# Cross-attention and a feed-forward in 4-bit blocks on eight cores: queries stacked on chip, maxima from the high halves, fp32 products behind

## The chip, the cores and the metric

The kernel runs on the 8 cores of one Trainium2 chip. The batch of 32 is split, 4 to a core, and the cores exchange nothing. The metric is the device time in microseconds of the slowest core.

## What is computed

For each of 32 batches `x` is 100 x 256 and the context 361 x 256; the context is key and value at once, in 16 heads of width 16. Cut to what matters:

```python
scores = einsum('bhqd,bhkd->bhqk', heads(layernorm(x)), heads(ctx)) + mask
att = relu((softmax(scores) @ heads(ctx)) @ wo.T + wo_b)
x = x + att
def fp4(t):                      # blocks of 16 along the last dimension
    scale = max(abs(block)) / 6  # at least 1e-12
    return nearest_of(0, .5, 1, 1.5, 2, 3, 4, 6)(block / scale) * scale
xq = fp4(layernorm(x))
h = silu(xq @ fp4(w_gate).T) * (xq @ fp4(w_up).T)     # inner width 704
x = x + fp4(h) @ fp4(w_down).T
```

The scores need more than fp16, so keys and queries are each split into an fp16 high and an fp16 low half; high x high + low x high + high x low is summed. The mask is zero in this run, and a flag computed on chip chooses the code for that case.

## The kernel before, in words

Each engine has its own program with semaphore waits, and the order of every program is written out by hand: the lists of calls at the end of each block (`sync` from L292, `gpsimd` from L438, `scalar` from L600, `vector` from L876, `tensor` from L1240). An engine that waits holds up all that stands behind it in its list.

Attention of a batch b, on TensorE unless said otherwise:

1. `turn_queries` (L1050) transposes the normalized queries; ScalarE (`high_queries`, L526) and VectorE (`low_queries`, L747) write the fp16 halves, which go to HBM (`spill_queries`) and come back as rows of `query_stack` (`stack_queries`, L274). Keys are cast by ScalarE (`high_keys`), their low half is made on GpSimd (`low_keys`, L376), and both go out and come back as `key_stack` (`spill_keys`, `stack_keys`, L249). `key_stack` has room for three batches.
2. `max_scores` (L1183): for each of 16 heads a product of 361 columns into one of three banks; VectorE's `read_max` (L759) takes the maximum of each row. For b = 0 the product takes the high halves alone (32 rows, L1204), for the others the 96 stacked rows (L1199), so it waits for the stacks.
3. `turn_max` transposes the 16 maxima; clamped to fp16 they become row 97 of the query stack by a DMA (`stack_max`), against a row of ones in the key stack, so that `scores` (L1209, 12 units of two products, L1230) comes out with the maximum subtracted. ScalarE takes the exponentials (L546).
4. `attend` (L1115, 3 a batch) multiplies by the values and a column of ones; `sum_rows`, `turn_reciprocals` (L1087) and VectorE's `normalize_att` (L772) divide by the sums, on the transposed side; `project` (L1099) multiplies by wo; `middle` (L775) adds x and takes the moments.

The three weights are quantized beside this: VectorE block maxima (L784) and reciprocals, GpSimd ratio (L385), ScalarE three passes that build a rounding constant (`w_magic`, L553), GpSimd or VectorE `w_round`, VectorE `w_grid` (L802), GpSimd two products with the high and the low bits of the scale (`w_parts`, L411), and TensorE and ScalarE transpose and copy both parts (`turn_weights`, `w_copy`; 24 turns). x and h go the same way in small (L808, L814, L821, L834, L426, L435), and both are split in a high and a low fp32r part, so that `gate_up` and `down` sum three fp32r products (`split_product`, L1132) for each fp32 one. A unit u is half of the 704 inner columns of one batch: 8 units, PSUM banks for two of them.

A PE branch on the mask flag (L1427) stands ahead of all products of the attention.

## Time and profile before

| | us |
|---|---|
| median of 3 runs (143.76 to 146.86) | 145.03 |
| span of the profiled execution, slowest core | 142.0 |
| spans of the 8 cores | 134.7 to 142.0 |
| PE busy | 102.6 |
| VectorE busy | 95.5 |
| ScalarE busy | 73.0 |
| GpSimd busy | 70.8 |

The profile is of one execution, on its slowest core; the page gives that execution's time as its span alone, 142.0 us, which is 3.0 under the median of the timed runs. A busy share counts an instruction from its start to its end, and ends overlap the next start, so that a pitch read from a merged line of the timeline is shorter than a mean duration.

### The profile page before, as it was taken

The page shows a single profiled execution, that of the slowest core. Times are in us where ns is not written, and L with a number is a line of the kernel's source. Part 1 is how long each engine was busy: PE and PEld are TensorE (multiplying, and loading weights), DVE is VectorE, ACT ScalarE, POOL GpSimd, SP SyncE. Part 2 cuts the span into 40 slices and gives each one's busy share as a digit, 9 for nine tenths or more (in the row PEclk, how much of TensorE's full clock was granted, in tenths as well). Part 3 has the DMA queues.
Part 4 walks back from the last instruction along what each step waited for, and adds up shares of the span by engine and source line. Part 5 has one row for each costly group of instructions (what it writes and reads, how often), then busy time and mean ns, then how long its engine had stood idle before and what let it go on. Part 6 is the DMA issues. An engine that isn't in the chain of part 4 may idle for free.

```text
span 142.0 us, 2766 instructions; the slowest of 8 cores (134.7 to 142.0 us)
## 1 busy us (share of the span) xinstructions
PE 102.6 (72%) x1021; PEld 77.7 (55%) x1021; DVE 95.5 (67%) x208; ACT 73.0 (51%) x145; POOL 70.8 (50%) x85
## 2 busy tenths in 40 slices
PE   0002367500797279999999799999998997798992
PEld 0001122100354248778777377677997887797781
DVE  2516689950697016573649998818899989999921
ACT  3046349294085034554434889795683456644310
POOL 3032972993049980009408301200977868999500
PEclk9999999999999999999999999999999999999999
DMA  2999687889268992348103000000000000000110
GB/s 67 260 317 332 206 245 175 185 188 197 78 153 126 192 239 85 136 125 162 24 0 123 0 5 0 1 5 0 5 2 5 0 0 5 0 5 7 30 49 29
DMA packets 11999, 13.35 MB, mean 94 GB/s; under 512 B 4104, under 2 KB 10448, under 8 KB 11984
## 3 DMA queue, kind: packets, MB, share of 16 engines
q1 hardware_dynamic: 11984, 13.14, 37.2%
q8 instruction: 10, 0.16, 0.5%
q14 instruction: 5, 0.04, 0.1%
HBM read 10.40 MB, written 2.71 MB: 92 GB/s over the span
## 4 chain that ended last, share of the span: by engine, by line
PE 33%; DMA 24%; DVE 16%; issue 8%; SPq 6%; POOL 5%; ACT 5%; ACTq 0%; POOLq 0%
DMA key_stack<-key_rows 10%; DMA key_t<-in_keys_t 7%; PE psum L1136 6%; PE psum L1230 5%; PE psum L1128 5%; PE psum L1199 5%; DMA query_rows<-q_lo 4%; DMA key_rows<-k_lo 4%; PE psum L1076 3%; DVE w_raw L808 3%; PE psum L1105 3%; DVE w_g L814 3%; SPq L249 2%; PE psum L1084 2%; DVE neg_max L759 2%
## 5 line engine op out<-in xcount | busy, mean ns | idle before, releaser
L759 DVE TENSOR_REDUCE neg_max<-psum 100x1 f32<-100x361 f32 x64 | 30.5, 521 | 19.6 <-PE psum L1199 18.0
L546 ACT ACTIVATE probs<-psum 128x400 f32<-128x400 f32 (+1 forms) x48 | 22.7, 505 | 17.5 <-PE psum L1230 17.1
L1199 PE MATMUL psum<-key_stack,query_stack 96*100 96x361 f16 x48 | 19.6, 457 | 10.5 <-DMA key_stack<-key_rows 9.7
L1230 PE MATMUL psum<-query_stack,key_stack 97*128 97x200 f16 (+1 forms) x96 | 18.1, 301 | 0.9 <-ACT probs L546 0.4
L418 POOL TENSOR_TENSOR w_part_hi<-w_g,w_top 128x1536 fp32r<-128x1536 f32 (+1 forms) x3 | 8.2, 2738 | 18.6 <-DVE w_g L802 18.6
L1199 PEld LDWEIGHTS psum<-key_stack,query_stack 96*100 96x100 f16 x48 | 7.5, 166 | 15.0 <-DMA key_stack<-key_rows 10.4
L1128 PE MATMUL psum<-probs,val_ones 128*17 128x100 f32 (+1 forms) x384 | 12.5, 280 | 3.5 <-issue 3.5
L1230 PEld LDWEIGHTS psum<-query_stack,key_stack 97*128 97x128 f16 (+1 forms) x96 | 10.7, 130 | 6.2 <-issue 2.1
L1128 PEld LDWEIGHTS psum<-probs,val_ones 128*17 128x17 f32 (+1 forms) x384 | 9.3, 108 | 5.4 <-issue 4.4
L1204 PE MATMUL psum<-k_hi,q_hi 32*100 32x361 f16 x16 | 7.1, 527 | 6.3 <-issue 4.5
L1136 PE MATMUL psum<-wgu_hi,x_hi 128*100 128x352 f32 x32 | 10.9, 340 | 0.0
L1136 PE MATMUL psum<-wgu_lo,x_hi 128*100 128x352 f32 x32 | 10.3, 323 | 0.0
L1136 PE MATMUL psum<-wgu_hi,x_lo 128*100 128x352 f32 x32 | 10.3, 323 | 0.0
L385 POOL TENSOR_TENSOR w_raw<-w_raw,w_inv 128x1536 f32<-128x1536 f32 (+1 forms) x3 | 8.2, 2733 | 2.2 <-DVE w_inv L788 2.2
L426 POOL TENSOR_TENSOR x_ratio<-x_val,x_inv 100x256 f32<-100x256 f32 x4 | 2.5, 624 | 12.2 <-DVE x_inv L834 12.2
L1105 PE MATMUL psum<-wo_t,att_raw 128*100 128x256 f32 x32 | 8.2, 402 | 0.0
L418 POOL TENSOR_TENSOR w_part_lo<-w_g,w_scale 128x1536 fp32r<-128x1536 f32 (+1 forms) x3 | 8.2, 2739 | 0.0
L568 ACT CAST wgu_hi<-psum 128x512 fp32r<-128x512 f32 (+1 forms) x8 | 3.6, 455 | 8.9 <-PE psum L1076 8.7
L1048 PE MATMUL psum<-ident,mask_sum 100*1 100x100 f32 x1 | 0.3, 324 | 10.8 <-ACT w_g L597 10.8
L1204 PEld LDWEIGHTS psum<-k_hi,q_hi 32*100 32x100 f16 x16 | 2.3, 162 | 10.3 <-DVE neg_max L759 5.3
L435 POOL TENSOR_TENSOR w_g<-w_g,h_scale 100x352 f32<-100x352 f32 x8 | 6.5, 814 | 2.7 <-DVE w_g L814 2.7
L1076 PE MATMUL psum<-ident_r,w_part_lo 128*128 128x128 f32 (+2 forms) x36 | 6.8, 295 | 1.3 <-ACT wd_lo L568 0.8
(106 smaller groups left out, 263.2 us busy)
## 6 DMA issues: line engine op xcount, KB each, us to landing
key_stack<-key_rows SPq DMA_DIRECT2D x12, 180.5 KB, 5.1
val_ones<-in_values SPq DMA_DIRECT2D x4, 408.0 KB, 5.7
key_t<-in_keys_t SPq DMA_DIRECT2D x4, 361.0 KB, 9.5
query_stack<-query_rows SPq DMA_DIRECT2D x12, 100.0 KB, 4.0
w_raw<-in_w_gate SPq DMA_DIRECT2D x1, 768.0 KB, 9.6
w_raw<-in_w_up SPq DMA_DIRECT2D x1, 768.0 KB, 11.3
key_rows<-k_hi SPq DMA_DIRECT2D x4, 180.5 KB, 5.2
key_rows<-k_lo SPq DMA_DIRECT2D x4, 180.5 KB, 5.8
```

Source lines behind the costliest of these rows:

```text
L385: nc.gpsimd.tensor_tensor(by_block(w_raw[i][:, :]), by_block(w_raw[i][:, :]), per_block(w_inv[i][:, :], P, w_n[i]), ALU.mult).then_inc(s[" ...
L418: nc.gpsimd.tensor_tensor(by_block(w_part[k][:, 0:w_n[i]]), by_block(w_g[i][:, :]), per_block((w_top, w_low)[k][i][:, :], P, w_n[i]), ALU. ...
L435: nc.gpsimd.tensor_tensor(by_block(deq[k][i][:, :]), by_block(grid[k][i][:, :]), per_block(scale[k][i][:, :], S, widths[k]), ALU.mult).the ...
L546: nc.scalar.activation(probs[kt][0:rows, j, :, :].rearrange("p g q -> p (g q)"), psum[0:rows, SCORE + n % 2, 0:GS * S], ACT.Exp).then_inc( ...
L759: nc.vector.tensor_reduce(neg_max[b % 2][:, h:h + 1], psum[0:S, MAXB + (H * b + h) % MAX_BANKS, 0:L], AX.X, ALU.max, negate=True).then_inc ...
L1076: last = nc.tensor.transpose(turn_bank(rows, BANK).bitcast(F32R)[:, col:col + cols], src, ident_r[0:cols, 0:cols])
L1105: last = nc.tensor.matmul(proj_bank, att[b][:, g, :], wo_t[:, g, :], start=(g == 0), stop=(g == GS - 1))
L1128: last = nc.tensor.matmul(att_bank[PAIR * j:PAIR * j + VW, g * S:(g + 1) * S], val_ones[b][0:rows, kt, h * VW:(h + 1) * VW], probs[kt][0:r ...
L1136: product = nc.tensor.matmul(dst, lhs(l, k), rhs(r, k), start=(first and i == 0), stop=(last and i == len(terms) - 1))
L1199: last = nc.tensor.matmul(dst, query_stack[0:SPLIT_ROWS, b % STACKS, a, c, :], key_stack[0:SPLIT_ROWS, b % STACKS, a, :], start=True, stop ...
L1204: last = nc.tensor.matmul(dst, q_hi[0][rows, half, c, :], k_hi[0][rows, half, :], start=True, stop=not masked)
L1230: last = nc.tensor.matmul(dst, key_stack[0:used, b % STACKS, a, n0:n0 + rows], query_stack[0:used, b % STACKS, a, :, :].rearrange("p c q - ...
```

## The change

The kernel is largely rewritten with the same stages:

- Queries are no longer sent through HBM. ScalarE writes them in token rows, high and low, in padded tiles (`high_pairs`, `high_queries`; GpSimd `low_queries`); fp16 transposes on TensorE (`turn_high`, 4 a batch; `turn_stack`, 16 a batch) and ScalarE copies (`copy_high`, `copy_stack`) make the operands. Tiles that need zeros are cleared by VectorE at the start.
- The maxima of all batches come from the high halves alone (32 rows), so no stack is waited for; VectorE adds the mask and takes the maximum in one two-source instruction with an accumulated output. The maximum goes as row 97 against a row of -1. The stacks have room for all four batches.
- 36 zero products of 256 columns are issued at the start, and two zero products ahead of each maximum of batch 0, one ahead of each of batch 1.
- The attention is turned back into token rows (`turn_att`), normalized there, and turned again (`turn_out`); `project` has three products in place of four.
- Weights, x and h are not split: one dequantizing pass (`w_dequantize`), 12 turns and copies in place of 24, fp32 products in `gate_up` and `down`. ScalarE's `w_magic` has one pass in place of three; rounding and grid are two-source VectorE instructions with a scalar, for all three weights.
- The branch on the flag now stands behind the thirteenth maximum of batch 0, and the first x, key and mask of the batch are loaded ahead of the rest. All orders are written anew.

Its core:

```diff
+            def high_pairs(b):
+                act.wait_ge(x_loaded[b], 16)
+                act.wait_ge(s["q_shift"], b + 1)
+                if b < 2:
+                    act.wait_ge(s["zeroed"], 2)
+                else:
+                    act.wait_ge(s["high_turned"], b - 1)
+                src = x_in[:, b, :].rearrange("s (a c n) -> s a c n", c=2, n=DH)
+                for c, dst in enumerate(in_pairs(b % 2)):
+                    nc.scalar.activation(dst, src[:, :, c, :], ACT.Identity, bias=q_shift[:, b:b + 1], scale=q_rstd[:, b:b + 1]).then_inc(s["q_paired"], 1)
...
+            def high_queries(b):
+                act.wait_ge(x_loaded[b], 16)
+                act.wait_ge(s["q_shift"], b + 1)
+                if b < 2:
+                    act.wait_ge(s["zeroed"], 4)
+                else:
+                    act.wait_ge(s["stack_turned"], 2 * (b - 1))
+                src = x_in[:, b, :].rearrange("s (a c n) -> s a c n", c=2, n=DH)
+                for c in range(2):
+                    dst = queries[b % 2][:, c::2, 0:LOW].rearrange("s a (t n) -> s a t n", t=2)[:, :, :, DH * c:DH * (c + 1)]
+                    nc.scalar.activation(dst, src[:, :, c, :].unsqueeze(2).broadcast_to([S, PAIRS, 2, DH]), ACT.Identity,
+                                         bias=q_shift[:, b:b + 1], scale=q_rstd[:, b:b + 1]).then_inc(s["q_high"], 1)
...
+            def copy_stack(b, half):
+                act.wait_ge(s["stack_turned"], 2 * b + half + 1)
+                if b >= 2:
+                    act.wait_ge(s["scores_ready"], UNITS * (b - 1))
+                dst = q_stack[b % 2][:, PAIRS * half:PAIRS * (half + 1), :]
+                nc.scalar.copy(dst.rearrange("p h q -> p (h q)"), stack_turn).then_inc(s["stack_copied"], 1)
...
+            def low_queries(b):
+                pool.wait_ge(s["q_normed"], b + 1)
+                pool.wait_ge(s["q_high"], 2 * (b + 1))
+                for c in range(2):
+                    nc.gpsimd.tensor_tensor(in_stack(b % 2, LOW, c), q_norm[:, b, :].rearrange("s (a c n) -> s a c n", c=2, n=DH)[:, :, c, :],
+                                            in_stack(b % 2, 0, c), ALU.subtract).then_inc(s["q_low"], 1)
...
+            def w_dequantize(i):
+                pool.wait_ge(s["w_gridded"], i + 1)
+                pool.wait_ge(s["w_scaled"], i + 1)
+                nc.gpsimd.tensor_tensor(by_block(w_raw[i][:, :]), by_block(w_g[i][:, :]), per_block(w_scale[i][:, :], P, w_n[i]),
+                                        ALU.mult).then_inc(s["w_dequantized"], 1)
...
-            def w_round(i):
-                pool.wait_ge(s["w_magic"], i + 1)
-                nc.gpsimd.tensor_tensor(w_raw[i][:, :], w_raw[i][:, :], w_g[i][:, :], ALU.add).then_inc(s["w_rounded"], 1)
...
-            def w_parts(i, k):
-                pool.wait_ge(s["w_split"], i + 1)
-                pool.wait_ge(s["w_gridded"], i + 1)
-                if i:
-                    pool.wait_ge(s["w_turned"], TURN0[i - 1] + (k + 1) * len(TURNS[i - 1]) // 2)
-                nc.gpsimd.tensor_tensor(by_block(w_part[k][:, 0:w_n[i]]), by_block(w_g[i][:, :]), per_block((w_top, w_low)[k][i][:, :], P, w_n[i]),
-                                        ALU.mult).then_inc(s["w_parts"], 1)
...
             def w_magic(i):
                 act.wait_ge(s["w_ratioed"], i + 1)
                 if i == 0:
                     act.wait_ge(s["mask_summed"], 1)
-                nc.scalar.activation(w_g[i][:, :], w_raw[i][:, :], ACT.Abs, scale=ROUND).then_inc(s["w_abs"], 1)
-                act.wait_ge(s["w_abs"], i + 1)
-                act.wait_ge(s["cleared"], 6)
-                nc.scalar.activation(w_g[i][:, :], w_g[i][:, :], ACT.Relu, bias=minus_least[:, :]).then_inc(s["w_above"], 1)
-                act.wait_ge(s["w_above"], i + 1)
-                nc.scalar.activation(w_g[i][:, :], w_g[i][:, :], ACT.Identity, bias=least[:, :]).then_inc(s["w_magic"], 1)
+                nc.scalar.activation(w_g[i][:, :], w_raw[i][:, :], ACT.Abs, scale=ROUND).then_inc(s["w_magic"], 1)
...
+            def constants():
+                nc.vector.memset(blank[:, :], 0.0).then_inc(s["blanked"], 1)
+                for tile in (*q_pairs, *queries):
+                    nc.vector.memset(tile[:, :, :], 0.0).then_inc(s["zeroed"], 1)
+                nc.vector.memset(att_bank, 1.0).then_inc(s["att_cleared"], 1)
...
+            def read_max(b, h):
+                if h == 0:
+                    dve.wait_ge(mask_loaded[b], 16)
+                dve.wait_ge(s["max_ready"], H * b + h + 1)
+                i = (H * b + h) % MAX_BANKS
+                nc.vector.tensor_tensor_reduce(sifted[i][:, :], psum[0:S, MAXB + i, 0:L], mask_t[:, b, :], 1.0, LOWEST,
+                                               ALU.add, ALU.max, maxima_of[b][:, h:h + 1]).then_inc(s["max_read"], 1)
...
-            def read_max(b, h):
-                if h == 0 and b >= 2:
-                    dve.wait_ge(s["nm_turned"], b - 1)
-                dve.wait_ge(s["max_ready"], H * b + h + 1)
-                nc.vector.tensor_reduce(neg_max[b % 2][:, h:h + 1], psum[0:S, MAXB + (H * b + h) % MAX_BANKS, 0:L], AX.X, ALU.max,
-                                        negate=True).then_inc(s["max_read"], 1)
...
+            def normalize_att(b):
+                dve.wait_ge(s["sums_recip"], b + 1)
...
+                nc.vector.tensor_tensor(by_block(att[b % 2][:, :]), psum[0:S, TURN, :].rearrange("q (h d) -> q h d", d=PAIR)[:, :, 0:DH],
+                                        per_block(att_rec[b % 2][:, :], S, D), ALU.mult).then_inc(s["att_normed"], 1)
...
             def w_round(i):
                 dve.wait_ge(s["w_magic"], i + 1)
-                nc.vector.tensor_tensor(w_raw[i][:, :], w_raw[i][:, :], w_g[i][:, :], ALU.add).then_inc(s["w_rounded_last"], 1)
+                nc.vector.scalar_tensor_tensor(w_raw[i][:, :], w_g[i][:, :], LEAST, w_raw[i][:, :], ALU.max, ALU.add).then_inc(s["w_rounded"], 1)
...
             def w_grid(i):
-                if i < PIECES - 1:
-                    dve.wait_ge(s["w_rounded"], i + 1)
-                else:
-                    dve.wait_ge(s["w_rounded_last"], 1)
-                nc.vector.tensor_tensor(w_g[i][:, :], w_g[i][:, :], w_raw[i][:, :], ALU.subtract).then_inc(s["w_gridded"], 1)
...
+            def warm(n):
+                pe.wait_ge(s["blanked"], 1)
+                for _ in range(n):
+                    nc.tensor.matmul(psum[:, SCORE, 0:256], blank[:, 0:P], blank[:, 0:256], start=True, stop=True)
...
+            def turn_high(b, after=None):
...
+                for k in range(HALVES):
+                    for c in range(2):
+                        g = 2 * k + c
+                        last = nc.tensor.transpose(high_turn[:, g * S:(g + 1) * S], q_pairs[b % 2][:, c, k * P:(k + 1) * P], ident16[0:S, 0:S])
+                last.then_inc(s["high_turned"], 1)
...
+            def turn_stack(b, half):
...
+                for n in range(PAIRS):
+                    last = nc.tensor.transpose(stack_turn[:, n * S:(n + 1) * S], queries[b % 2][:, PAIRS * half + n, :], ident16[0:S, 0:S])
+                last.then_inc(s["stack_turned"], 1)
...
+            def max_scores(b, h, fill=0):
+                n = H * b + h
+                k, j, c = h // (2 * JS), h // 2 % JS, h % 2
+                if h == 0:
+                    pe.wait_ge(s["k_high"], b + 1)
+                    pe.wait_ge(s["high_copied"], b + 1)
+                if n >= MAX_BANKS:
+                    pe.wait_ge(s["max_read"], n - MAX_BANKS + 1)
+                dst = psum[0:S, MAXB + n % MAX_BANKS, 0:L]
+                for _ in range(fill):
+                    nc.tensor.matmul(dst, blank[:, 0:S], blank[:, :], start=True, stop=True)
+                rows = slice(PAIR * j, PAIR * (j + 1))
+                nc.tensor.matmul(dst, q_high_t[b % 2][rows, 2 * k + c, :], k_hi[b][rows, k, :], start=True, stop=True).then_inc(s["max_ready"], 1)
...
+            def turn_att(b, after):
                 pe.wait_ge(s["att_copied"], b + 1)
+                wait_turn_bank(after)
                 for g in range(GS):
-                    last = nc.tensor.matmul(sum_bank[:, JS * g:JS * g + JS], att_raw[b][:, g, :], ident[:, DH::PAIR], start=True, stop=True)
-                last.then_inc(s["sums_ready"], 1)
...
+            def turn_out(b, after):
+                pe.wait_ge(s["att_normed"], b + 1)
+                wait_turn_bank(after)
+                for k in range(HALVES):
+                    last = nc.tensor.transpose(out_turn[:, k * S:(k + 1) * S], att[b % 2][:, k * P:(k + 1) * P], ident[0:S, 0:S])
+                last.then_inc(s["out_turned"], 1)
...
             def project(b, after):
                 if b == 0:
                     pe.wait_ge(wo_loaded, 16)
-                pe.wait_ge(s["att_normed"], b + 1)
+                    pe.wait_ge(bias_loaded, 16)
+                pe.wait_ge(s["out_copied"], b + 1)
                 wait_turn_bank(after)
-                for g in range(GS):
-                    last = nc.tensor.matmul(proj_bank, att[b][:, g, :], wo_t[:, g, :], start=(g == 0), stop=(g == GS - 1))
+                nc.tensor.matmul(proj_bank, ones[0:1, :], bias[:, :], start=True, stop=False)
+                for k in range(HALVES):
+                    last = nc.tensor.matmul(proj_bank, att_t[b % 2][:, k, :], wo_t[:, k, :], start=False, stop=(k == HALVES - 1))
                 last.then_inc(s["projected"], 1)
...
-            def split_product(dst, lhs, rhs, steps, first=True, last=True):
-                terms = [(l, r, k) for k in steps for l, r in ((0, 0), (0, 1), (1, 0))]
-                for i, (l, r, k) in enumerate(terms):
-                    product = nc.tensor.matmul(dst, lhs(l, k), rhs(r, k), start=(first and i == 0), stop=(last and i == len(terms) - 1))
-                return product
...
+                    for k in range(HALVES):
+                        last = nc.tensor.matmul(dst[u % len(SETS)], x_t[b % slots["x"]][:, k, :], wgu[:, k, cols], start=(k == 0), stop=(k == HALVES - 1))
+                    last.then_inc(s[done], 1)
...
+            warm(36)
+            turn_high(0)
+            max_scores(0, 0, 2)
+            max_scores(0, 1, 2)
+            turn_high(1, after=("maxima", 0))
+            max_scores(0, 2, 2)
+            turn_stack(0, 0)
...
+            sum_flag()
...
+            max_scores(0, 12, 2)
             pe.wait_ge(s["mask_flagged"], 1)
             flagged = nc.tensor.value_load(mask_flag[0:1, 0:1], min_val=0, max_val=1)
-            with nc.tensor.If(flagged > 0):
-                attend_and_feed(True)
+            with nc.tensor.If(flagged < 1):
+                behind_flag(False)
```

The new order of TensorE has the 16 maxima of batches 0 and 1 ahead of every score, four of batch 2, and then scores(0), scores(1) between the maxima of batches 2 and 3. `turn_max(2)` and `turn_max(3)` stand behind the last maximum, scores(2) and scores(3) behind these, and `gate_up(0)` behind scores(3). On VectorE the passes over the weights stand between the maxima: three `w_maxima`, `w_round(0)` in batch 1; `w_grid(0)` and two inversions in batch 2; `w_round(1)`, `w_grid(1)` in batch 3.

## Rows read from the trace of the kernel before

**Rows 1.** Cores: span and mean granted TensorE clock of each core.

```profile
core 1: 140.7 us, clock 0.915
...
core 2: 142.0 us, clock 1.000
```

**Rows 2.** Busy time of each engine by stretches of 10 us, slowest core.

```profile
core 2: us, PE busy (x) PEld busy (x) DVE busy (x) ACT busy (x) POOL busy (x), PEclk, DMA share, GB/s
...
30.00:40.00 10.00, 3.51 (x12) 1.86 (x13) 3.69 (x8) 3.76 (x4) 3.13 (x3) 1.00 0.70 157
...
60.00:70.00 10.00, 10.00 (x101) 7.79 (x101) 5.70 (x10) 4.35 (x10) 5.57 (x2) 1.00 0.55 117
...
120.00:130.00 10.00, 8.41 (x66) 7.89 (x63) 9.65 (x24) 5.55 (x14) 9.34 (x16) 1.00 0.02 3
```

**Rows 3.** Timeline of the start: deviation of queries, mask flag, first products, paced maxima.

```profile
7.86 1.05 POOL L368 TENSOR_TENSOR q_rstd<-q_rstd,neg_half 100x4 f32<-100x4 f32 x1
...
11.48 0.14 DVE L874 TENSOR_SCALAR mask_flag<-mask_any 1x1 int32<-1x1 f32 x1
...
16.68 0.80 PE L1204 MATMUL psum<-k_hi,q_hi 32*100 32x361 f16 x2 [4.52 <-issue]
...
24.96 2.72 DVE L759 TENSOR_REDUCE neg_max<-psum 100x1 f32<-100x361 f32 x6
```

**Rows 4.** Timeline: products of the maxima that waited for transfers, and their reader.

```profile
36.04 0.84 PE L1199 MATMUL psum<-key_stack,query_stack 96*100 96x361 f16 x2 [8.65 <-DMA key_stack<-key_rows]
...
53.01 0.54 PE L1199 MATMUL psum<-key_stack,query_stack 96*100 96x361 f16 x1 [1.02 <-DMA key_stack<-key_rows]
```

**Rows 5.** Groups of instructions by line and form: VectorE, ScalarE, GpSimd.

```profile
L759 DVE TENSOR_REDUCE neg_max<-psum 100x1 f32<-100x361 f32 x64 | 30.5, 521 | 19.6 <-PE psum L1199 18.0 <-PE psum L1204 1.2
...
L847 DVE TENSOR_TENSOR w_raw<-w_raw,psum 100x352 f32<-100x352 f32 x8 | 3.8, 488 | 0.0
...
L814 DVE SCALAR_TENSOR_TENSOR x_grid<-x_grid,x_ratio 100x256 f32<-100x256 f32 x4 | 1.7, 419 | 0.1
...
L802 DVE TENSOR_TENSOR w_g<-w_g,w_raw 128x1536 f32<-128x1536 f32 x2 | 3.5, 1742 | 0.0
...
L862 DVE MEMSET psum<- 128x400 f32 x1 | 0.4, 392 | 0.9 <-PEq L1467 0.9
...
L516 ACT ACTIVATE q_norm<-x_in,q_shift,q_rstd 100x256 f32<-100x256 f32 x4 | 2.4, 595 | 0.0
...
L546 ACT ACTIVATE probs<-psum 128x400 f32<-128x400 f32 x32 | 15.2, 506 | 12.9 <-PE psum L1230 12.6
...
L418 POOL TENSOR_TENSOR w_part_hi<-w_g,w_top 128x1536 fp32r<-128x1536 f32 x2 | 5.6, 2807 | 18.6 <-DVE w_g L802 18.6
```

**Rows 6.** Timeline of TensorE before and after 73 us: the same products.

```profile
69.80 0.81 PE L1199 MATMUL psum<-key_stack,query_stack 96*100 96x361 f16 x2
...
71.04 2.50 PE L1105 MATMUL psum<-wo_t,att_raw 128*100 128x256 f32 x8
...
84.98 0.55 PE L1230 MATMUL psum<-query_stack,key_stack 97*105 97x200 f16 x4
...
85.36 0.63 PE L1199 MATMUL psum<-key_stack,query_stack 96*100 96x361 f16 x3
...
85.97 1.94 PE L1105 MATMUL psum<-wo_t,att_raw 128*100 128x256 f32 x8
...
90.93 0.88 PE L1128 MATMUL psum<-probs,val_ones 128*17 128x100 f32 x32
```

**Rows 7.** Timeline of the end: gate and up products, GpSimd beside VectorE, result.

```profile
119.06 0.32 PE L1136 MATMUL psum<-wgu_hi,x_hi 128*100 128x352 f32 x1
...
119.39 0.32 PE L1136 MATMUL psum<-wgu_hi,x_lo 128*100 128x352 f32 x1
...
128.56 1.08 DVE L814 SCALAR_TENSOR_TENSOR w_g<-w_g,w_raw 100x352 f32<-100x352 f32 x1
...
139.37 0.42 DVE L858 TENSOR_TENSOR q_norm<-psum,x_mid 100x256 f32<-100x256 f32 x1 [1.79 <-PE psum L1136]
```

1433 lines of the change are left out of this document (660 added, 773 removed).

## The prediction

> **What bounds the kernel now.** I read the cores first: core 2 is the slowest and its granted clock is 1.00 to the end, while core 1 has 0.915 [rows 1]; nothing in this execution is put down to a lower clock. Then the busy times by stretches of 10 us: no engine bounds the whole. In 30 to 40 us all are idle for more than half, in 60 to 70 PE is busy for all of it, in 120 to 130 VectorE is, for 9.65 of 10 [rows 2]. So there are three stages, and I read a timeline for each.
>
> *Start and stacks, 0 to 53 us.* The first product of the maxima starts at 16.68; the flag that the branch waits for was written at 11.62 [rows 3]. From there VectorE paces the maxima, six in 2.72 us, or 0.453 us each [rows 3]. The maxima of batch 1 wait for the stacks (TensorE idle for 8.65 us up to 36.04), and those of batch 2 again to 53.01 [rows 4]. The group of the maxima has 30.5 us of work and 19.6 us of idle time ahead of it, 18.0 of it for products of the stacked kind [rows 5].
>
> *53 to 100 us.* PE is full. The same product of 361 columns comes every 0.30 us at 69.8 (two in 0.81, the second one's end being late) and every 0.15 us at 85.4 (three in 0.63): 1.2 and 2.4 GHz, with 1.00 granted in the stretch tables throughout [rows 2, 6]. The change comes between the projection at 71.0, eight records in 2.50, and what follows it; the next projection takes 1.94 [rows 6]. Busy time alone had not brought it up: the stretch 60 to 70 was full [rows 2].
>
> *The end, 100 to 142.* VectorE, TensorE and GpSimd hand 8 units of the feed-forward round. VectorE works nearly all the time, and where GpSimd is busy a two-source pass over SBUF is stretched (1.08 us for w_g of 352 columns) [rows 7]. The last result ends at 139.79, the span at 142.0: 2.2 us for the store [rows 1, 7].
>
> **The change, in a sum.** I follow it through VectorE up to the last maximum, through ScalarE for the exponentials of batches 2 and 3, and through TensorE from there.
>
> (a) *Start, 16.7 to 11.1 us.* VectorE begins at 0.9, the idle time ahead of its memset [rows 5], and clears 361 + 2x512 + 2x1552 + 400 = 4889 columns at 0.392/400 us [rows 5]: 4.8 us, to 5.7. Two statistics of x[0] (a 256-wide pass is 0.42 [rows 5], with the small one 0.7) end at 6.4; GpSimd's power is 1.05 for four columns [rows 3], with its neighbours 1.5, to 7.9. ScalarE writes two pairs (half as wide as the 0.595 pass, 0.45 each), two high tiles and the normalized x (0.6 each, from 0.595) and the copy (0.5, from the 400-wide exponential), 3.2 in all [rows 5]: first maximum at 11.1. The keys are loaded second, no longer behind mask and weight, and the branch is not in front. The 36 zero products lie in this wait.
>
> (b) *One maximum.* The new instruction has no row: PSUM and SBUF in, a 361-wide tile out and an accumulator out. From below it is the reduction's pitch, 0.453 [rows 3], since the product of a PSUM and an SBUF tile of 352 columns takes 0.488 from start to end as against 0.521 [rows 5]. From above I take a second pass over the row, 0.90. It is nearest to the first, plus a read-out of the accumulator that has to wait for the pass to end: I take 0.60. GpSimd does not hold it up, as only one source is in SBUF. TensorE in front has three products of 0.15 for a maximum of batch 0 at 2.4 GHz [rows 6], 0.45, so the zero products are hidden; at 1.2 GHz they would be 0.90 and set the pace.
>
> (c) *Batch 0, to 24.0.* First reading at 11.4; 16 x 0.60 = 9.6. The branch costs at most the 5.0 us from the flag to the first product [rows 3] and at least nothing; it stands behind the 13th product, and behind it on TensorE are the last three maxima, turn_stack(1, 1), and so all of VectorE's list; three banks are filled in front of it (1.8), so 3.2 is left on VectorE. ScalarE's copies of both batches' stacks end at about the same time, so the two share this wait. I take 3.0; if the branch were free about 2 would stay for ScalarE.
>
> (d) *Batch 1, to 41.8.* 16 x 0.60 = 9.6, four passes over weights of 1.7 (three block maxima, one rounding, by the 1.74 of w_g, two-source) = 6.9 [rows 5], an inversion and the clamp 1.3: 17.8. At 41 us the stacks are long there, so the scores of batch 0 start about as late as before, but with 36 maxima done, not 22.
>
> At the rounding a rule of the Trainium skill speaks against the change. The row: a two-source pass with a scalar over two fp32 tiles in SBUF, 100x256, takes 0.419 us [rows 5], no more than a plain one. The Trainium skill (Vector Engine (DVE) Microarchitecture Reference, section 7, Points that are easy to get wrong) says that such a pass with two sources in SBUF that are not bf16 has half the throughput; by it five such passes on this path would cost 1.6 us more each, 8 us. The trace does not agree with it, so I give it no more than 1 in 100, inside the slower rival.
>
> (e) *Batches 2 and 3, to 71.5.* 32 x 0.60 = 19.2; three passes of 1.74 = 5.2 [rows 5]; two inversions, two clamps, reciprocal, normalizing, middle(0) and the maxima and inversion of x(0), 5.3 by small rows of 0.2 to 0.5: 29.7. TensorE beside it at 2.4 GHz: 24 units of scores (four records in 0.45, 0.22 a unit) 5.4, five attends of 0.82, 28 maxima of 0.155, 12 turns and the small rest 5: 19 us [rows 6], hidden. ScalarE's 24 exponentials of 0.506 are 12.1 [rows 5], with stack copies and two one-pass constants 20, hidden.
>
> (f) *Scores of batches 2 and 3, to 93.* They stand behind turn_max(2), so nothing of them is hidden by the maxima. 2 us for the row of the maximum; then ScalarE: 24 x 0.506 = 12.1 [rows 5], and copies of weights, attention, outputs and x, constants and table load 7.4. TensorE's 16 us lie beside it.
>
> (g) *Feed-forward, to 132.7.* An fp32 product has two records here: eight records of 256 columns in 1.94 [rows 6], less the end of the last, 1.73, so 0.433 a product and 0.595 for 352 columns. The fp32r product of 352 comes every 0.16 (two starts 0.33 apart, 119.06 and 119.39 [rows 7]), three of them 0.48. So the unsplit product is dearer on TensorE: 32 x 0.595 = 19.1 and 24 x 0.433 = 10.4, where it was 15.4 and about 9.4. With weight turns 1.4 and attend, turns and projection 5.3 TensorE has 36.2. VectorE loses the two low passes and has 26. I add 3.5 for what waits: 39.7.
>
> (h) Result 0.4 and store 2.2 [rows 7]: span 135.3. Off the path go GpSimd's two w_parts a weight (2.8 each [rows 5]), two ScalarE passes a weight and 12 copies. The profiled execution has a span of 142.0, the median of the runs is 145.03, 3.0 above; 135.3 + 3.0 = 138.3, and I say **138.5**. Against before: 5.6 at the start, 18 of waiting for stacks [rows 5], some 9 of the lower clock (about half of the 20 us from 53 to 73); paid back are 56 x 0.147, 8, for the maxima, 3 for the branch, 5 for fp32, and some 10 because the scores of the last two batches run with no maxima beside them.
>
> **Rivals.**
>
> *Slower: the new maximum costs VectorE two passes.* All 64 stand in its queue, 16 of them partly under the branch, so 0.1 us is 5.6 us. At 0.90 it gives 138.5 + 17 = 155. It is level with before at 0.60 + 6.5/56 = 0.72. For: two fp32 sources, a write of 361 columns and an accumulator; VectorE is the engine that everything waits for. Against: the PSUM and SBUF product runs at the pace of the reduction [rows 5].
>
> *TensorE falls back to 1.2 GHz* after the zero products end (about 40 us). Stage (e) has then 32 us on TensorE in place of 19, 2.5 more than VectorE; stage (f) 27 in place of 16 against ScalarE's 19.5 until something brings the clock up, 2.5 more: 143.5. For: before, PE was full from 60 to 70 and stayed at the long pitch [rows 2, 6]. Against: from 73 on it held with much the same mix.
>
> *The maximum is as cheap as the reduction*, 0.453: 48 x 0.147 = 7 us, 131.5.
>
> *A die is held down.* Core 1's 0.915 over the span [rows 1] shows that it happens. At 0.915 the 36.2 us of (g) are 39.6 and the rest 2 more: 144. The Trainium skill (TensorE: Matmul & The Clock Gate, Part 1) has a peak-current limit at 13/16 once three cores of a die run dense products, not tripped by zeros; by it (g) would be 44.6 and the time 147. The trace has no core near it.
>
> **How the numbers follow.** Chances: forecast 0.42, cheap maximum 0.18, lower clock 0.20, dear maximum 0.14, a die held down 0.06. A measurement tells about 2% from no change, that is 142.1 and 147.9. Faster takes the forecast nearly whole (its own range is 134 to 143), the cheap maximum and a part of the lower clock: 0.62. Slower is the dear maximum and a little of the two clocks: 0.16; the rest, 0.22, is same. The range leaves out the dear maximum above 149 and little below 131.
>
> **What would show it.** First product of a maximum near 11; TENSOR_TENSOR_REDUCE at a pitch of 0.6; a gap of some 3 us on VectorE where the branch stands; no idle time of the maxima for key_stack; last maximum near 71, first gate product near 93; a gate product of 352 columns in two records 0.30 apart; GpSimd well under its 70.8 us. The forecast is wrong if the maxima come slower than every 0.72 us, if products of 361 columns are 0.30 apart between 42 and 70 us, or if the scores of batches 2 and 3 take more than 22 us.

## The result: slower by 18%, and where the profile after shows it

The changed kernel takes 172.2 us (median of 4 runs, 169.55 to 172.56) against 145.9 for the kernel before: a ratio of 1.178, 95% interval 1.150 to 1.207. The forecast was 138.5 with a range of 131 to 149: wrong in direction and far outside the range. The profiled execution has a span of 170.2 us. From here on medians are of all executions of a kernel, and ratios with their 95% intervals are of the fast ones alone, as in some executions the cores of one die show a lower clock and the time is a few per cent longer.

The cores come first, as in [rows 1]:

```profile
core 2: 170.2 us, clock 0.676
...
die 0 (median of its cores): 167.4 us, clock 0.698
die 1 (median of its cores): 166.7 us, clock 0.702
```

No die stands out; all eight cores have a mean granted clock of 0.68 to 0.71. In the page's line the granted clock (PEclk, tenths of full speed) is 2.4 GHz at 9 and 1.2 GHz at 5. The busy time of PE and its clock, in 40 slices of the span, from the page:

```profile
PE   6759999999956999999999989997899997899973
...
PEclk9995555555555555555555555559999999569998
```

PE is full nearly everywhere (153.1 us busy, 90%; before 102.6), and from the fourth slice to the 27th it runs at half of its clock: 1.2 GHz from about 12 to 114 us. The stretches, in the columns of [rows 2]:

```profile
10.00:20.00 10.00, 9.25 (x35) 3.76 (x35) 4.70 (x18) 5.73 (x11) 6.00 (x14) 0.61 1.04 291
20.00:30.00 10.00, 10.00 (x44) 4.50 (x44) 3.73 (x16) 5.03 (x9) 1.94 (x3) 0.50 0.96 251
...
60.00:70.00 10.00, 9.71 (x76) 5.43 (x76) 4.43 (x16) 4.50 (x10) 3.42 (x2) 0.50 0.00 0
...
110.00:120.00 10.00, 9.10 (x107) 6.40 (x104) 1.53 (x4) 6.30 (x15) 1.30 (x3) 0.77 0.01 2
```

From 20 to 30 us PE is busy for 10.00 of 10 at 0.50. The Trainium skill (TensorE: Matmul & The Clock Gate, Part 1, What's actually happening) says that the clock is set by how busy TensorE has recently been. By busy time this stretch should be at 1.00, so the measurement decides: 10.00 of 10 did not bring it up.

The clock is one half of it. The timeline of TensorE at the first maxima (clock up), in batch 0 (clock down), and among the scores of batch 0:

```profile
10.67 0.35 PE L1010 MATMUL psum<-k_hi,q_high_t 32*100 32x361 f16 x1
10.95 0.51 PE L1008 MATMUL psum<-blank 128*100 128x361 f16 x2
11.39 0.35 PE L1010 MATMUL psum<-k_hi,q_high_t 32*100 32x361 f16 x1
...
15.65 0.84 PE L1008 MATMUL psum<-blank 128*100 128x361 f16 x2
16.42 0.54 PE L1010 MATMUL psum<-k_hi,q_high_t 32*100 32x361 f16 x1
16.89 0.84 PE L1008 MATMUL psum<-blank 128*100 128x361 f16 x2
17.66 0.53 PE L1010 MATMUL psum<-k_hi,q_high_t 32*100 32x361 f16 x1
...
55.86 0.54 PE L1010 MATMUL psum<-k_hi,q_high_t 32*100 32x361 f16 x1
56.33 0.51 PE L1138 MATMUL psum<-q_stack,key_stack 97*128 97x200 f16 x2
56.77 0.54 PE L1010 MATMUL psum<-k_hi,q_high_t 32*100 32x361 f16 x1
```

Read the starts. A maximum of batch 0 with its two zero products repeats every 0.72 us (10.67 to 11.39) at 2.4 GHz and every 1.24 (16.42 to 17.66) at 1.2. Three products of 361 columns are 0.45 and 0.90 [rows 6], so 0.27 and 0.34 are over. They lie at the two changes between 32 and 128 rows, 0.14 and 0.17 each: 16.42 to 16.89 is 0.47 for a product of 0.30. Among the scores (97 rows) it is much the same: a maximum and the two products of a unit of scores repeat every 0.91 us (55.86 to 56.77) for 0.63 of columns, so 0.28 is over, 0.17 and 0.11. The Trainium skill (TensorEngine Tiling (Array Packing), Key Properties) has the rule for it: changing the tiling mode, not just the tile, drains TensorE. Each product of a maximum takes 32 rows and stands between products of 97 or 128, so it pays that twice; the trace agrees, with 0.11 to 0.17 us a change.

The weight loads (PEld) show what is lost. The first line is of the changed kernel; the second is of e3 below, where the neighbours of a maximum have its rows:

```profile
16.42 0.15 PEld L1010 LDWEIGHTS psum<-k_hi,q_high_t 32*100 32x100 f16 x1 [0.53 <-issue]
...
21.64 0.20 PEld L1009 LDWEIGHTS psum<-k_hi,q_high_t 32*100 32x100 f16 x1
```

At a change of rows the load starts with its product (16.42 both); without one it starts 0.29 us ahead of it (21.64 for 21.93), beside the product before.

VectorE, which the forecast had as the pace, waits instead:

```profile
L739 DVE CUSTOM_DVE_ANT_0 sifted<-psum,mask_t 100x361 f32<-100x361 f32 x64 | 32.7, 527 | 30.1 <-PE psum L1010 30.1
...
L1010 PE MATMUL psum<-k_hi,q_high_t 32*100 32x361 f16 x64 | 30.5, 527 | 2.8 <-DVE maxima L739 2.8
...
L1008 PE MATMUL psum<-blank 128*100 128x361 f16 x48 | 21.1, 507 | 2.0 <-ACT q_high_t L519 1.5
```

These answer to the first line of [rows 5]: 30.1 us of idle time ahead of the maxima in place of 19.6, now for the products themselves and not for stacks. Where three products were ready, the timeline of VectorE shows what the new maximum costs:

```profile
68.47 0.54 DVE L739 CUSTOM_DVE_ANT_0 sifted<-psum,mask_t 100x361 f32<-100x361 f32 x1 [0.28 <-PE psum L1010]
68.93 0.08 DVE L739 DVE_READ_ACCUMULATOR2_ANT maxima<- 100x1 f32 x1
68.93 0.53 DVE L739 CUSTOM_DVE_ANT_0 sifted<-psum,mask_t 100x361 f32<-100x361 f32 x1
69.39 0.08 DVE L739 DVE_READ_ACCUMULATOR2_ANT maxima<- 100x1 f32 x1
```

The read-out of the accumulator and the next maximum start together: a pitch of 0.46, the plain reduction's 0.453 [rows 3].

### The profile page after: what moved, and what is told of

The parts are those of the page before. It is cut to its first block, busy times and chain, and to the rows that moved or that the text cites. A ratio compares the mean times of both kernels' runs of the same rounds, so it can differ in the third digit from the quotient of the medians.

```text
span 170.2 us, 2681 instructions; the slowest of 8 cores (165.1 to 170.2 us)
## 1 busy us (share of the span) xinstructions
PE 153.1 (90%) x942; PEld 85.4 (50%) x942; DVE 90.9 (53%) x254; ACT 73.6 (43%) x149; POOL 58.6 (34%) x91
## 4 chain that ended last, share of the span: by engine, by line
PE 77%; DVE 8%; ACT 5%; DMA 4%; issue 3%; SPq 1%; ACTq 0%
PE psum L1010 12%; PE psum L1095 11%; PE psum L1138 9%; PE psum L1079 9%; PE psum L1117 8%; PE psum L1008 8%; PE psum L1030 5%; DMA x_in<-in_x 4%; PE psum L993 4%; PE psum L1056 4%; DVE sifted L739 3%; PE psum L1054 2%; DVE w_amax L765 2%; PE psum L1038 2%; DVE w_raw L775 2%
## 5 line engine op out<-in xcount | busy, mean ns | idle before, releaser
L739 DVE CUSTOM_DVE_ANT_0 sifted<-psum,mask_t 100x361 f32<-100x361 f32 x64 | 32.7, 527 | 30.1 <-PE psum L1010 30.1
L1010 PE MATMUL psum<-k_hi,q_high_t 32*100 32x361 f16 x64 | 30.5, 527 | 2.8 <-DVE maxima L739 2.8
L1138 PE MATMUL psum<-q_stack,key_stack 97*128 97x200 f16 (+1 forms) x96 | 22.5, 348 | 1.8 <-ACT probs L534 1.8
L1008 PE MATMUL psum<-blank 128*100 128x361 f16 x48 | 21.1, 507 | 2.0 <-ACT q_high_t L519 1.5
L1095 PE MATMUL psum<-wgu,x_t 128*100 128x352 f32 x64 | 20.5, 466 | 0.5 <-ACT wgu L566 0.5
L1010 PEld LDWEIGHTS psum<-k_hi,q_high_t 32*100 32x100 f16 x64 | 9.0, 155 | 22.6 <-issue 19.4
L1138 PEld LDWEIGHTS psum<-q_stack,key_stack 97*128 97x128 f16 (+1 forms) x96 | 10.3, 139 | 11.6 <-issue 6.4
L1117 PE MATMUL psum<-wd,h_t 128*100 128x256 f32 (+1 forms) x48 | 14.4, 448 | 1.5 <-ACT h_t L591 1.0
L1095 PEld LDWEIGHTS psum<-wgu,x_t 128*100 128x100 f32 x64 | 10.6, 172 | 7.6 <-issue 0.9
L1030 PE MATMUL psum<-ident,w_raw 128*128 128x128 f32 (+2 forms) x36 | 9.2, 368 | 1.5 <-ACT wd L566 1.5
## 6 DMA issues: line engine op xcount, KB each, us to landing
key_rows<-k_hi SPq DMA_DIRECT2D x4, 180.5 KB, 11.1
```

The lines of the kernel that those rows point to most:

```text
L739: nc.vector.tensor_tensor_reduce(sifted[i][:, :], psum[0:S, MAXB + i, 0:L], mask_t[:, b, :], 1.0, LOWEST, ALU.add, ALU.max, maxima_of[b][: ...
L1008: nc.tensor.matmul(dst, blank[:, 0:S], blank[:, :], start=True, stop=True)
L1010: nc.tensor.matmul(dst, q_high_t[b % 2][rows, 2 * k + c, :], k_hi[b][rows, k, :], start=True, stop=True).then_inc(s["max_ready"], 1)
L1030: last = nc.tensor.transpose(psum[0:rows, TURN, col:col + cols], src, ident[0:cols, 0:cols])
L1095: last = nc.tensor.matmul(dst[u % len(SETS)], x_t[b % slots["x"]][:, k, :], wgu[:, k, cols], start=(k == 0), stop=(k == HALVES - 1))
L1117: last = nc.tensor.matmul(down_bank[b % 2], h_t[u % slots["h"]][0:rows, k, :], wd[0:rows, part * PT + k, :], start=(part == 0 and k == 0), ...
```

## The experiments

Unless said otherwise each is an edit of the changed kernel. Ratios are to the kernel before; where none is given the medians beside each other tell enough.

**First four: what the zero products cost, and whether zeros are at fault.**

```diff
-                for _ in range(fill):                       # e1: none ahead of maxima
-                    nc.tensor.matmul(dst, blank[:, 0:S], blank[:, :], start=True, stop=True)
-            warm(36)                                        # e2: as e1, and none at the start
+                    nc.tensor.matmul(dst, blank[rows, 0:S], blank[rows, :], start=True, stop=True)   # e3
+                nc.vector.memset(blank[:, :], 1.0).then_inc(s["blanked"], 1)                         # e4
```

> Leaves out the 48 zero products ahead of the maxima of batches 0 and 1; the 36 at the start stay. Theory A (the zero products are the bound they were meant not to be: two of them and a weight load on either side make 1.24 us of a maximum of batch 0 and one makes 0.94 of a maximum of batch 1): without them VectorE sets the pace, one maximum each 0.60 us; (1.24 - 0.60) x 16 + (0.94 - 0.60) x 16 = 15.7 us saved, so about 156 against 172, and the granted clock is 0.50 from about 12 us as before, since the zero products did not keep it up. Rival B (the zero products do part of their work and the clock would be lower still for longer without them, also in the feed-forward): less than 5 us saved, or slower, 168 to 180, with the rise of the clock later than 115 us. Rival C (the order or the wait for the branch is what holds batch 0): the pitch stays over 1 us, and the time at 172.

Measured 159.2 us: 13 less, theory A. The granted clock is 0.50 from 13 to 92 us on the slowest core, and the first scores of batch 0 start at 41.82 in place of 53.30.

> Leaves out all 84 zero products, the 36 at the start too. Theory A: the clock of the start is lost anyway at 12 us, so the run without them is within 1 us of the one that keeps the 36: about 156. Rival B (what was brought up at the start is worth something later): 3 us or more slower than with the 36. First product of the maxima at 10.5 to 11.5 in both.

Measured 159.1 (ratio 1.109, 1.086 to 1.131): the 36 are worth nothing either.

> All zero products stay, but those ahead of a maximum read the same 32 rows of the array as the maximum, not 128. Theory A1 (two thirds of the cost of a zero product's neighbourhood is streaming, 0.30 us each at 1.2 GHz, and 0.17 is a weight load that is not hidden at each change between 128 and 32 rows): the maxima of batch 0 come each 0.90 us, those of batch 1 each 0.60, 0.34 us less for 32 maxima, 11 us: about 161. Rival A2 (the 0.17 is there at each change of weights whatever the rows): pitches of 1.24 and 0.94 and a time of 172 again. Rival D (32 rows in use mean still less for the clock): the same pitches as A1 but a clock that rises later than 115 us, time 165 or more.

Measured 165.4 (1.150, 1.105 to 1.195). With the zero products on the same 32 rows the starts of maxima are 0.90 us apart in batch 0 (21.03 and 21.93) and 0.60 in batch 1, as A1 has it; the change of rows costs 0.17. The whole fell by 7, not 11: the time is rival D's, but not its clock, which is 1.00 by 110 us on all cores. Where the missing 4 us went is open.

> The zero products become products of ones: the same 84 products, the tile is set to 1.0 (their results are overwritten by the products behind them). Rival E (operands of zero are what lets the clock fall at 12 us, as they switch nothing in the array): the granted clock stays 1.00 through batches 0 and 1, the pitch of a maximum there is 0.60 to 0.75, and the time 140 to 150. Theory A (what is in the operands plays no part): pitch 1.24 and 0.94, clock 0.50 from 12 us on, 172 within 2%.

Measured 170.7: what is in the operands plays no part. But one core of the eight kept its clock through batches 0 and 1, by chance:

```profile
core 2: 154.3 us, clock 0.787
core 3: 167.7 us, clock 0.691
```

The same program was 10 to 13 us shorter there than on the other three cores of its die (164.3 to 167.7).

**Next four: can dense blocks bring the clock up and hold it?**

```diff
-            warm(36)                       # e6, e7, e9 to e14, e16: the start without a gap
+            warm(46)
             turn_high(0)
+            warm(14)
...
                 max_scores(1, 11, 1)
+                warm(10)                   # e5, e7 (e5 without zeros ahead of maxima); also behind max_scores(1, 13, 1), and 12 behind (1, 15, 1)
```

> No zero products ahead of maxima; in their place three blocks of 10, 10 and 12 products of 256 columns behind the 12th, 14th and 16th maximum of batch 1, where TensorE otherwise waits 2.2 to 2.9 us at a time for VectorE. Theory F (back-to-back full products bring the clock up wherever they stand, and the stream of scores, attends and turns behind holds it): granted clock 1.00 from about 38 us; the stretch from the first scores of batch 0 to the first gate product, 66 us at 0.50 to 92 us and then 1.00, falls to 45 to 55; time 140 to 147 against 159 without the blocks. Rival G (the mix of this stage does not hold it: it falls again within a few us of the last block): 155 to 160, a stretch at 1.00 of under 10 us.

Measured 159.5 (1.101, 1.080 to 1.122): rival G. The clock rises on seven of eight cores between 35 and 45 us and is 0.50 to 0.52 on all from 45 to 50.

> The changed kernel with 60 zero products at the start in place of 36, 14 of them behind the first turn, so that TensorE has no gap of over 0.3 us between 1.3 us and the first maximum; the zero products ahead of the maxima stay. Theory F1 (it was the gap of 1.0 and of 1.5 us ahead of the first maximum that lost the clock on 15 of 16 cores seen): clock 1.00 through batches 0 and 1 on most cores, pitch of a maximum 0.72 and 0.57 us as on the one core that kept it, about 12 to 15 us less than 172, 157 to 161. Rival G1 (the mix of products of 128 and 32 rows loses it with no gap): clock 0.50 from 12 to 17 us on as before, 172 within 2%.

Measured 158.3, 14 less than the changed kernel: F1. All eight cores have 1.00 from 10 to 20 us and 0.84 or more from 20 to 30. The gap of 1.0 and 1.5 us ahead of the first maximum had lost it. Even so the pitch of a maximum is 0.72 (14.70 and 15.42):

```profile
14.70 0.35 PE L1010 MATMUL psum<-k_hi,q_high_t 32*100 32x361 f16 x1
14.98 0.51 PE L1008 MATMUL psum<-blank 128*100 128x361 f16 x2
15.42 0.35 PE L1010 MATMUL psum<-k_hi,q_high_t 32*100 32x361 f16 x1
```

From 33 us on it is the same as e1: 0.50 to 90 us but for short stretches, first product of the gate at 108.2.

> All three together: 60 zero products at the start with no gap, those ahead of maxima on the same 32 rows, and the three blocks in the idle time of batch 1. Theory F: clock 1.00 from 5 us to the end but for single stretches, pitch of a maximum in batches 0 and 1 that of VectorE, 0.455 to 0.6 us; 137 to 145. Rival G: the same as without the bridge, 150 to 165, with the clock at 0.50 in most of 40 to 90 us.

Measured 168.5, missed by both: the start is bridged as in e6, but with the zero products on 32 rows the clock falls at 17 us, though TensorE is busy for 9.84 of the 10 us up to 20. Beside e6 this differs, up to 30 us, by the rows of the zero products alone. The stretch from 10 to 20 us of e6 and of e7, each on its slowest core:

```profile
10.00:20.00 10.00, 10.00 (x67) 5.03 (x65) 6.49 (x26) 7.91 (x15) 6.00 (x14) 1.00 1.04 280
...
10.00:20.00 10.00, 9.84 (x75) 6.30 (x72) 6.34 (x27) 7.94 (x15) 6.24 (x15) 0.85 1.01 272
```

From 20 to 30 us they are at 1.00 and at 0.50, busy for 9.61 and for 10.00.

This one is an edit of the kernel before, behind the last maximum of batch 0, with a tile of zeros of its own:

```diff
+                for _ in range(56):
+                    nc.tensor.matmul(psum[:, SCORE, 0:256], blank[:, :], blank[:, :].unsqueeze(1).broadcast_to([P, 2, P]), start=True, stop=True)
                 for h in range(0, 2):
                     max_scores(1, h)
```

> The kernel before, with one block of 56 products of zeros, 256 columns each, in TensorE's idle time of 8.65 us ahead of the first stacked maximum; nothing else. Theory F (its clock was low to 73 us only because nothing dense came earlier): the scores and maxima of 361 columns come 0.15 us apart from about 36 us on, and the TensorE-bound stretch from 53 to 73 us ends some 5 to 9 us sooner: 136 to 141 against 146. Rival G (it falls again in the idle stretch of 3.5 us at 45 us): the pitch at 54 us is 0.30 again, and the time 146 within 1%.

Measured 145.3 (1.008, 1.004 to 1.012): rival G, though not by the idle stretch at 45 us that it names: the pitch of 361 columns is 0.30 again from 38 us.

**Third four: the rows of the maxima.** The 32-row products stand between others from 40 to 95 us too, so this edit gives each product of a maximum all 128 rows:

```diff
-                nc.tensor.matmul(dst, q_high_t[b % 2][rows, 2 * k + c, :], k_hi[b][rows, k, :], start=True, stop=True)
+                nc.tensor.matmul(dst, q_high_t[b % 2][:, 2 * k + c, :], k_hi[b][:, k, :], start=True, stop=True)
```

> The changed kernel with the bridged start (60 zero products), and every product of a maximum reads all 128 rows of its two tiles in place of its own 32; each maximum is then that of a sum over four pairs of heads and not the reference's. Theory H (what lets the clock stay down from 40 to 100 us is that the 28 maxima between the scores occupy a quarter of the array; before, the same maxima had 96 rows): the clock is back at 1.00 well before 80 us, and the time is 3 to 15 us under the 158.3 of the bridged start with 32 rows, 143 to 155. It also takes the weight loads that show at each change of rows away: pitches of 0.45 us or VectorE's in batches 0 and 1. Rival J (the rows of the maxima play no part in that stage, the turns, attends and waits decide): clock 0.50 from about 32 to over 90 us again, 153 to 159.

Measured 141.3 (0.980, 0.973 to 0.988): theory H, 17 us less than e6 by this edit alone, and 2% under the kernel before.

The other three: e10 and e11 keep 32 rows and have the blocks behind the same maxima as e5, now of 20, 20 and 24; e10 has zero products in batches 2 and 3 too; e12 is e9 with the blocks.

```diff
-            def max_scores(b, h, fill=0):
+            def max_scores(b, h, fill=1):          # e10
```

> Bridged start, three blocks of 20, 20 and 24 zero products in the idle time at the end of batch 1, and one zero product of 128 rows ahead of each maximum of batches 2 and 3 too (32 more). Theory H2 (the stage from 40 us holds the clock if it comes in with it up and its 32-row products have 128-row ones beside them): clock 1.00 until past 60 us, 138 to 150. Rival J2 (it falls in any case, and the 32 products at 1.2 GHz cost 0.30 to 0.47 us each on an engine that is full): 165 to 175, slower than the 158.3 of the bridged start alone.

Measured 178.2 (171.7 to 186.2; its cores differ by up to 17 us, so its size is rough): more zero products among 32-row ones make it worse on most cores. A unit of maximum, zero product and scores takes 1.21 us (48.72 to 49.93) at 1.2 GHz. But two cores of the profiled execution held 1.00 from 60 to 70 us, where the other six have 0.50, and they were the shortest (156.3 and 154.9, against 164.5 to 172.2): a stream with 32-row products can run at the upper level, but here it seldom did.

> Bridged start and the three blocks, with nothing added in batches 2 and 3. Theory K (a clock that is up at 40 us, where the scores begin, is held by what follows): 1.00 from 5 us to the end of the scores, 138 to 146. Rival L (the stage loses it within 10 us whatever it comes in with): 1.00 up to 40 to 50 us, then 0.50; at most 5 us less than the bridged start's 158.3, so 153 to 159.

Measured 161.2 (1.115, 1.107 to 1.122): rival L by the clock; the time is 2 us above its range. All cores have 1.00 from 40 to 45 us, when the scores begin, and 0.50 or 0.51 from 50 to 60. A clock that is up on entry is not held.

> Bridged start, three blocks, and all maxima over 128 rows (each maximum is then that of a sum over four pairs of heads). Theory H and K together: clock 1.00 from 5 us to the feed-forward, and the time shows what this order of work is worth with TensorE at 2.4 GHz throughout: the forecast's 138.5, less 5 to 8 us since a maximum measured 0.455 us on VectorE and not 0.60: 130 to 139. Rival L: clock 0.50 from 45 us, 150 or more.

Measured 142.8 (0.985, 0.976 to 0.995). With 128 rows the clock is 1.00 through 50 to 70 us on all cores, but the blocks bring nothing over e9, and 130 to 139 was too low.

**Last five: the rows alone, and maxima of 128 rows with the reference's values.** e13, e14 and e17 compute what the reference does:

```diff
-                nc.scalar.copy(q_high_t[b % 2][:, :, :].rearrange("p g q -> p (g q)"), high_turn).then_inc(s["high_copied"], 1)
+                for j in range(JS):       # strip[:, j] is 1 in rows 32j to 32j + 31, else 0
+                    nc.scalar.mul(q_high_t[b % 2][:, j, :, :].rearrange("p g q -> p (g q)"), high_turn, strip[:, j:j + 1]).then_inc(s["high_copied"], 1)
...
+                nc.tensor.matmul(dst, q_high_t[b % 2][:, j, 2 * k + c, :], k_hi[b][:, k, :], start=True, stop=True)
```

> Maxima over 128 rows that give the reference's values: ScalarE writes the turned queries four times, each time with three of the four strips of 32 rows at zero, so a product of 128 rows sums one head alone. Three more ScalarE copies of 400 columns a batch, some 0.5 us each, 6 us in all. Bridged start, zero products ahead of the maxima as in the changed kernel. Theory H3 (rows that hold zeros count for the clock as others do): clock as with the sums over all strips, high from 50 us on, 141 to 146, the extra being the ScalarE copies of batches 0 and 1. Rival M (zeros in three of four strips are to the clock what 32 rows are): 0.50 to over 90 us, 155 to 163.

Measured 145.1 (139.8 to 147.0), H3 by the clock: 1.00 from 50 to 60 us on all cores. Rows of zeros do as well as others for the clock.

> The padded 128-row maxima and the bridged start, without the 48 zero products ahead of maxima. Theory N (the maxima hold the clock by themselves): within 1.5 us of the run with them. Rival O (in batches 0 and 1, where VectorE sets the pace, TensorE is idle for over half of the time and loses the clock at about 15 us without them; at 1.2 GHz a maximum still takes 0.30, under VectorE's 0.455, so little is lost there): clock 0.50 from 15 to 45 or 50 us, and again within 2 us. The two differ in the clock's column, not in the time, if the stage from 40 us on brings it up by itself.

Measured 143.9 (0.984, 0.978 to 0.990), with the clock at 0.50 from 35 to 45 us on all cores, and at 0.88 or more from 50 to 60: theory N for the time, O for the clock.

> The changed kernel, with no other edit than that the products of the maxima read all 128 rows (each maximum is that of a sum over four pairs of heads): 36 zero products at the start, the gap ahead of the first maximum, zero products ahead of maxima. Theory H: at 1.2 GHz a maximum of batch 0 has three products of 0.30, 0.90 us, with no weight load that shows; it is also denser, so the clock may come back within batch 0 or 1; the stage from 40 us on at 1.00. 141 to 150, so 22 to 31 us of the 27 that the change lost are the rows of the maxima. Rival P (the bridge is needed as well): 0.50 to over 80 us, 160 or more.

Measured 144.7 (0.983, 0.975 to 0.991): the rows of the maxima alone take off 27 us, the whole loss. This is the run to lay beside the changed kernel. In batch 0, at 1.2 GHz, a maximum is 0.90 (14.95 to 15.85), and the clock comes up there by itself; among the scores a pair of units is 0.63 us (44.88 to 45.51), where it was 0.91 at the same clock:

```profile
14.95 0.51 PE L1010 MATMUL psum<-k_hi,q_high_t 128*100 128x361 f16 x1
15.25 0.81 PE L1008 MATMUL psum<-blank 128*100 128x361 f16 x2
15.85 0.51 PE L1010 MATMUL psum<-k_hi,q_high_t 128*100 128x361 f16 x1
...
44.88 0.51 PE L1010 MATMUL psum<-k_hi,q_high_t 128*100 128x361 f16 x1
45.18 0.54 PE L1138 MATMUL psum<-q_stack,key_stack 97*128 97x200 f16 x2
45.51 0.51 PE L1010 MATMUL psum<-k_hi,q_high_t 128*100 128x361 f16 x1
```

Its stretches from 50 to 70 us, where the changed kernel had 0.50:

```profile
50.00:60.00 10.00, 8.56 (x121) 5.87 (x118) 8.28 (x28) 9.11 (x15) 2.99 (x2) 1.00 0.12 21
60.00:70.00 10.00, 9.07 (x138) 6.21 (x140) 8.90 (x32) 7.18 (x16) 4.75 (x6) 1.00 0.01 2
```

> Bridged start, maxima over 128 rows (sums over four pairs of heads), without the 48 zero products ahead of maxima. Theory N: the zero products are worth nothing here, 140 to 143 against 141.3 with them. Rival O2 (they hold the clock up to 30 us and that helps the start of the scores): 2 us or more slower.

Measured 143.5 (0.987, 0.981 to 0.992). Beside e9 (141.3; 0.980, 0.973 to 0.988) it is 2.2 us more by the medians and 0.6% by the ratios, and the intervals overlap: between N and O2 this is open. What the zero products are worth beside 128-row maxima is at most about 2 us.

> The padded 128-row maxima with no zero product at all, neither at the start nor ahead of maxima. Theory N2 (the rows of the maxima are the whole cause, the zero products are worth nothing): clock low to 45 or 50 us, then 1.00; 142 to 146, within 2 us of the padded kernel with the bridged start (143.9). Rival Q (without a first rise the stage from 40 us on does not bring it up by itself): products of scores at the long pitch to over 80 us, 153 or more.

Measured 143.3 (0.977, 0.966 to 0.988): no zero product anywhere, the reference's maxima, 29 us under the changed kernel. Against the kernel before (median 144.0 beside it) it is 0.5% less by the medians and 2.3% by the ratio, which rests on two executions, of 139.3 and 140.6.

## Why the prediction was wrong, step by step

The stages of the forecast beside the changed kernel and the same kernel with 128-row maxima (e15), in us (starts; the forecast has the end of the last maximum):

| | forecast | changed | e15 |
|---|---|---|---|
| first product of a maximum | 11.1 | 10.67 | 10.57 |
| first scores of batch 0 | 41.8 | 53.30 | 42.42 |
| last product of a maximum | 71.5 | 93.7 | 68.2 |
| first product of the gate | 93 | 123.60 | 95.74 |
| span | 135.3 | 170.2 | 142.3 |

```profile
53.30 0.85 PE L1138 MATMUL psum<-q_stack,key_stack 97*128 97x200 f16 x4
...
123.60 2.58 PE L1095 MATMUL psum<-wgu,x_t 128*100 128x352 f32 x8 [0.50 <-ACT wgu L566]
```

and of e15:

```profile
42.42 0.87 PE L1138 MATMUL psum<-q_stack,key_stack 97*128 97x200 f16 x4
...
95.74 2.58 PE L1095 MATMUL psum<-wgu,x_t 128*100 128x352 f32 x8 [0.50 <-ACT wgu L566]
```

The loss against e15 is 10.9 us up to the first scores, 17.0 from there to the gate (14.6 of it up to the last maximum), and nothing behind. The first part goes with the zero products too (e1: 41.82), the second hardly: e1 still takes 66.2 us from the first scores to the gate.

(a) *Start: held*, 10.67 for 11.1.

(b) *One maximum: the step that failed.* It said: "TensorE in front has three products of 0.15 for a maximum of batch 0 at 2.4 GHz [rows 6], 0.45, so the zero products are hidden; at 1.2 GHz they would be 0.90 and set the pace." The measured numbers are 0.72 and 1.24, as the changes of rows had no term. The 361-column rows that I priced from are all products of 96 rows among products of 97 and 128 [rows 6]; the 32-row row of before [rows 3] is a pair of its own kind and shows no such cost. What follows it in the same trace does: the second of the pair starts at 16.98 and a transpose of 100 rows at 17.41, 0.43 for a product of 0.30.

```profile
16.98 0.50 PE L1204 MATMUL psum<-k_hi,q_hi 32*100 32x361 f16 x1
17.41 0.43 PE L1056 MATMUL psum<-ident,q_norm 100*128 100x100 f32 x1
```

And the clock was at the lower level, which I took to be excluded by the zero products. VectorE's price in the same step was too high: 0.46, the cheap maximum's, not 0.60. That rival was right in its mechanism and worth nothing, as VectorE was not the bound.

(c) *The branch: 3.0 us forecast, none seen.* Behind the 13th maximum (27.77) the next product starts at 28.24, the usual distance.

(d) *The time came out in e15, 42.42 for 41.8, but by luck.* Two terms were too dear, 3.0 for the branch and 32 x 0.14 = 4.5 for the maxima, and VectorE waited instead: from 11.4 to 42.42 it is busy for 23.93 of 31.02 us, with 5.6 of idle time for products of maxima and 1.1 for weights. The passes of 1536 columns take 1.75 us, so the rule of halved throughput was rightly set aside; one, at 47.95, took 3.02 beside a GpSimd pass of 1.55 over keys.

(e) and (f) *TensorE hidden at 2.4 GHz: failed*, 70.3 us from the first scores to the gate for 51.2. At 1.2 GHz and with 0.28 us more for each maximum that stands between scores, TensorE is the bound: 40.4 us to the last maximum where e15 takes 25.8. e15 takes 53.3 in all, which looks like a sum only 2 us off; but its parts are 25.8 and 27.5 for 29.7 and 21.5, so (e) was too dear and (f) too cheap, with the clock of e15 at 0.65 from 70 to 80 us.

(g) *Feed-forward: the fp32 price held, the waits were short.* From the first product of the gate to the end it is 46.6 us in both for 42.3. A gate product has two records 0.30 apart, as forecast. (The 9.4 us set down for the down product of before are 8.5 by its pitch there, 72 products 0.118 apart; only the comparison with before uses them.) 2.7 of the 4.3 missing us are a dip of the clock, which falls while TensorE waits for the copies of the last weight; the first two units of the down product are long (six records in 2.85 and 2.77, later 1.46):

```profile
145.84 2.85 PE L1117 MATMUL psum<-wd,h_t 128*100 128x256 f32 x6 [0.50 <-issue]
...
148.82 2.77 PE L1117 MATMUL psum<-wd,h_t 128*100 128x256 f32 x6
...
157.01 1.46 PE L1117 MATMUL psum<-wd,h_t 128*100 128x256 f32 x6
```

*The rival of a die held down* rests on a misreading. Core 1's 0.915 [rows 1] is the stage from 47 to 71 us at 0.50, and 24 of 140.7 us at half rate are that mean; core 2 goes through the same stage at the same long pitch [rows 6] and only its column reads 1.00. So the row shows no die held down, but the lower level once more. Nor does e15 show one: its eight cores are at 1.00 from 100 to 105 us, with TensorE busy for all of it.

*The rival of the lower clock* named the right engine and was given 0.20, but 5 us, where the changed kernel is 27.9 us of span behind e15: it assumed 2.4 GHz to 42 us, and products of unchanged density at half the rate. I had read in the rows that TensorE was full from 60 to 70 us and stayed at the long pitch [rows 2, 6], and wrote that busy time had not brought it up; the step from there, to ask which products had, and whether the change takes their rows away, was not made.

That the change of rows and the lower clock are two effects is shown by e3 and e15 at the same clock (0.90 for 1.24, 0.63 for 0.91). That the second hangs on the rows of the products is shown by e6 against e7 and e9. Whether in the stage from 40 us it is the rows in use or the idle bits at the changes that keep the clock down was not taken apart. Nor are the maxima all of it: from 95 to 110 us, behind the last of them, the slowest core of the changed kernel stays at 0.50, busy for 13.98 of 15 us, while cores 3, 4 and 6 are at 1.00 from 105.

```profile
95.00:110.00 15.00, 13.98 (x134) 8.49 (x131) 7.17 (x16) 6.53 (x16) 4.49 (x6) 0.50 0.01 3
```

What keeps it there is open.

In the kernel before, in e2 and in e17 the clock's column reads 1.00 until the first change is recorded, at 1.2 GHz too; there only the pitch tells the level.

## What to carry to other kernels

A product of few rows beside products of many costs two changes of rows, 0.11 to 0.17 us each here, beyond its columns: price it by its neighbours, and pad it with rows of zeros where the operand can be written so. To see whether TensorE will hold its clock, look at how the stream is made up, not at its busy share; filling idle time with products that the stream does not need cost 13 us here beside 32-row maxima, and was worth at most about 2 beside 128-row ones. When a sum meets the measurement, compare its stages too: here errors cancelled in (d), and again in (e) with (f). When a rival's condition makes an engine the bound, price it over the whole stretch for which the condition may hold.
